# Sixteen context buffers, stack and key loads requested by the stage that uses them, and global maxima by halves, in a fused attention kernel

## The edit

The context buffer of the local stage gets 16 places for 4. The second quarter of the first group's stacks is no longer requested in `project` but first in `local_attention`. The keys of the last two head groups for the global stage are requested at the start of `global_attention` instead of the end of the stage before. There the scores tile is split in two halves, each with its own maximum, which are then combined; the matmul that makes the extra rows and its copy stand earlier in TensorE's and ScalarE's programs.

```diff
# project
-                    if QT < t <= 3 * QT:
+                    if QT < t <= 2 * QT:
                         first_stacks((t - 1) // QT - 1, (t - 1) % QT)
# local_attention
-        CR = 4
+        CR = 16
         cx = sb("cx", [P, CR, HG, HD])
...
                 v_group(0)
-                for q in range(NQ // 2, NQ):
+                for q in range(1, NQ):
...
                 sp.wait_ge(x_done, N)
-                for k in range(len(COMBOS)):
-                    load_stack(sp, kst[:, 1, :, :], kq[:, 1, heads_of(2), :, :], 1, T, HALF, g.glo_in[2], [k])
-                for k in range(len(COMBOS)):
-                    load_stack(sp, qst[:, 1, :, :], kq[:, 1, heads_of(3), :, :], 1, T, 0, g.glo_in[3], [k])
                 for s in cx_out:
                     sp.wait_ge(s, 16 * N // CR)
# global_attention
+        nhalf = sb("nhalf", [P, NG * PAIRS, HALVES])
-        psS = pb("psS", [P, T])
+        psS = [pb(f"psS{b}", [P, T // HALVES]) for b in range(HALVES)]
...
             def _(sp):
+                kq = g.qk_dram.rearrange("i (m h d) t -> i m h d t", m=2, d=HD)
+                for hg in (2, 3):
+                    load_stack(sp, keys(hg), kq[:, 1, hg * HG:(hg + 1) * HG, :, :], 1, T, 0, g.glo_in[hg])
...
                 def largest(m):
-                    dve.wait_ge(scored, m + 1)
-                    dve.tensor_reduce(out=nmax[:, m:m + 1], in_=psS[:, :], axis=AX.X, op=ALU.max,
-                                      negate=True).then_inc(maxed, 1)
+                    for b in range(HALVES):
+                        dve.wait_ge(scored, HALVES * m + b + 1)
+                        dve.tensor_reduce(out=nhalf[:, m, b:b + 1], in_=psS[b][:, :], axis=AX.X, op=ALU.max,
+                                          negate=True).then_inc(half_maxed, 1)
+                    dve.wait_ge(half_maxed, HALVES * (m + 1))
+                    dve.tensor_tensor(nmax[:, m:m + 1], nhalf[:, m, 0:1], nhalf[:, m, 1:2], ALU.min).then_inc(maxed, 1)
...
             def _(act):
+                rows(0)
                 for hg in range(NG):
                     for s in range(PAIRS):
+                        if s:
+                            rows(hg * PAIRS + s)
...
+                    if hg + 1 < NG:
+                        rows((hg + 1) * PAIRS)
                     act.wait_ge(pv_done, hg + 1)
...
             def _(pe):
                 def scores(hg, s):
-                    if m:
-                        pe.wait_ge(maxed, m)
-                    for k in range(T // 512):
+                    for b in range(HALVES):
+                        if m:
+                            pe.wait_ge(half_maxed, HALVES * (m - 1) + b + 1)
+                        for k in range(2):
...
+                        mm.then_inc(scored, 1)
                 def rows(hg, s):
-                    if s and hg:
-                        pe.wait_ge(cx_ready, hg)
+                    if m > PAIRS:
+                        pe.wait_ge(cx_ready, hg if s else hg - 1)
...
                 scores(0, 0)
                 scores(0, 1)
+                rows(0, 0)
                 for hg in range(NG):
-                    rows(hg, 0)
                     transposed(hg, 0, 0)
                     transposed(hg, 0, 1)
                     if hg:
                         turn(hg - 1)
                     transposed(hg, 1, 0)
                     transposed(hg, 1, 1)
+                    rows(hg, 1)
                     if hg + 1 < NG:
                         scores(hg + 1, 0)
-                    rows(hg, 1)
                     transposed(hg, 2, 0)
                     transposed(hg, 2, 1)
                     transposed(hg, 3, 0)
                     transposed(hg, 3, 1)
                     if hg + 1 < NG:
                         scores(hg + 1, 1)
+                        rows(hg + 1, 0)
                     values(hg)
```

More of the change, by code:

```diff
@@ L853, in global_attention @@
         swapped = [sem(f"swapped{hg}") for hg in range(NG)]
-        ends_out = sem("ends_out")
+        ends_out, half_maxed = sem("ends_out"), sem("half_maxed")
         def keys(hg):
@@ L931, in _, with rows @@
             def _(act):
+                def rows(m):
+                    act.wait_ge(rows_done, m + 1)
+                    act.activation(gst[PADROW:KALL, 2 * m:2 * m + 2, :],
+                                   psM[PADROW:KALL, 0:P].rearrange("p (h n) -> p h n", n=SLOTS),
+                                   ACT.Copy).then_inc(rows_copied, 1)
+                rows(0)
                 for hg in range(NG):
                     for s in range(PAIRS):
[L934 to L938, removed]
+                        if s:
+                            rows(hg * PAIRS + s)
                         for h in range(2 * s, 2 * s + 2):
@@ L956, in scores @@
                         pe.wait_ge(g.glo_in[hg], 16 * len(COMBOS))
-                    if m:
-                        pe.wait_ge(maxed, m)
-                    for k in range(T // 512):
[L960 to L964, removed]
+                    for b in range(HALVES):
+                        if m:
+                            pe.wait_ge(half_maxed, HALVES * (m - 1) + b + 1)
+                        for k in range(2):
+                            for h in range(2):
+                                at = b * (T // HALVES) + k * 512
+                                mm = pe.matmul(psS[b][h * SLOTS:(h + 1) * SLOTS, k * 512:(k + 1) * 512],
+                                               gst[0:KS, 2 * m + h, :], keys(hg)[0:KS, 2 * s + h, at:at + 512],
+                                               start=True, stop=True)
+                        mm.then_inc(scored, 1)
                 def rows(hg, s):
```

## The computation

```python
q = _split_heads(hidden_states @ Wq + bq)
k = _split_heads(hidden_states @ Wk + bk)
v = _split_heads(hidden_states @ Wv + bv)
ctx = _local_attention(q, k, v)      # blocks of 128 queries, each over 256 keys
idx = _global_index(q)               # first, last, and 62 tokens of largest query norm, per head
qg = jnp.take_along_axis(q, idx[..., None], axis=-2)
g_scores = jnp.einsum('nhqd,nhkd->nhqk', qg, k) / math.sqrt(d)
g_probs = jax.nn.softmax(g_scores, axis=-1)
g_ctx = jnp.einsum('nhqk,nhkd->nhqd', g_probs, v)
ctx = ctx.at[bn, bh, idx].set(g_ctx)
```

## Baseline

| | |
|---|---|
| time, median of 3 runs | 1451.25 us (1446.64 to 1452.29) |
| the profiled execution's own time | 1447.58 us |
| its span | 1445.9 us |
| mean granted TensorE clock | 0.925 |
| busy: TensorE / VectorE / ScalarE / GpSimd | 1200.4 / 773.8 / 596.5 / 284.4 us |
| first request of projection's successor / first local scores / last local context | 87.35 / 88.08 / 263.31 us |
| scores matmuls of the global stage, first and last start | 272.2, 308.1 us |
| busy share of the transfer engines, fourth slice of 40 (108 to 145 us) | 8 tenths |
| stack load of 256 KB / 64 KB, median from issue to landing | 4.5 / 2.3 us |
| value load of 1,088 KB / context store of 32 KB, the same | 8.8 / 2.7 us |

### Its profile

How to read it: one execution, slowest core, us unless ns; L and a number is a source line. 1 busy time by engine, 2 the same in 40 slices (tenths; PEclk the granted TensorE clock), 3 DMA queues, 4 the chain that set the end, 5 groups by cost and what they waited for, 6 DMA issues and landing times. The chain is left out here.

```text
span 1445.9 us, 23123 instructions
## 1 busy us (share of the span) xinstructions
PE 1200.4 (83%) x8647; PEld 724.8 (50%) x8648; DVE 773.8 (54%) x1423; ACT 596.5 (41%) x984; POOL 284.4 (20%) x403
## 2 busy tenths in 40 slices
PE   6965899572999999468895778777769999999998
PEld 5833566351555666223342444444447455555557
DVE  5764877335331111269698788888866931111114
ACT  2443788343311222164786666666634311111112
POOL 5620273051160000212000233333320000000000
PEclk9976999685899999778997999999989999999999
DMA  4768444307710111320300111111133200000001
GB/s 146 233 183 195 103 106 113 94 5 276 259 59 19 44 44 44 109 87 10 55 0 19 40 36 36 43 36 44 36 87 98 64 0 0 0 1 0 0 0 58
DMA packets 100340, 100.67 MB, mean 70 GB/s; under 512 B 27998, under 2 KB 81790, under 8 KB 100238
## 3 DMA queue, kind: packets, MB, share of 16 engines
q1 hardware_dynamic: 97166, 94.93, 22.9%
q0 software_dynamic: 3072, 4.36, 1.1%
HBM read 69.58 MB, written 29.28 MB: 68 GB/s over the span
## 5 line engine op out<-in xcount | busy, mean ns | idle before, releaser
L2184 DVE SCALAR_TENSOR_TENSOR y<-y,sc_CBm 128x1024 f32<-128x1024 f32 x86 | 125.7, 1478 | 33.6 <-ACT y L2246 33.3
L2705 ACT ACTIVATE tl_gelu<-tl_G 128x512 f32<-128x512 f32 x64 | 38.2, 597 | 248.1 <-PE tl_U L2756 248.1
L2281 PE MATMUL sc_D<-x 128*128 128x512 bf16 x256 | 77.2, 384 | 66.3 <-ACT y L2246 36.2
L2756 PE MATMUL tl_U<-tl_xT,tl_w1T 128*128 128x512 f32 x256 | 120.3, 592 | 0.0
L2756 PE MATMUL tl_G<-tl_xT,tl_w1T 128*128 128x512 f32 x256 | 120.3, 592 | 0.0
L1995 PE MATMUL si_B<-si_xnT,si_wT 128*128 128x512 f32 x256 | 115.4, 611 | 5.0 <-ACT ss_z L1926 4.4
L2558 DVE SCALAR_TENSOR_TENSOR ss_z<-tl_gelu,tl_U 128x512 f32<-128x512 f32 x32 | 22.0, 687 | 136.9 <-ACT tl_gelu L2705 136.9
L2246 ACT ACTIVATE y<-sc_D 128x1024 f32<-128x1024 f32 x86 | 85.3, 1036 | 7.3 <-PE sc_Yd L2326 7.1
L648 DVE TENSOR_REDUCE loc_nmax<-loc_psS 128x2 f32<-128x512 f32 (+1 forms) x128 | 79.6, 663 | 11.3 <-PE loc_psS L767 11.1
L1995 PEld LDWEIGHTS si_B<-si_xnT,si_wT 128*128 128x128 f32 x256 | 49.4, 196 | 71.7 <-issue 60.4
L1510 PE MATMUL ex_bank<-ex_wgu,ex_xnT 128*128 x184 | 82.9, 593 | 0.6 <-ACT ex_xnT L1395 0.6
(11 more groups left out here) (367 smaller groups left out, 2377.6 us busy)
## 6 DMA issues: line engine op xcount, KB each, us to landing
ex_wgu<-in_L_ffn_gate_up_proj SPq DMA_DIRECT2D x8, 1024.0 KB, 14.0
qst<-rest_qk SPq DMA_DIRECT2D x30, 256.0 KB, 4.5
kst<-rest_qk SPq DMA_DIRECT2D x30, 256.0 KB, 4.4
rest_qk<-proj_parts SPq DMA_DIRECT2D x24, 256.0 KB, 3.3
vall<-rest_v SPq DMA_DIRECT2D x4, 1088.0 KB, 8.8
rest_v<-proj_vrow SPq DMA_DIRECT2D x16, 256.0 KB, 2.2
ex_wd<-in_L_ffn_down_proj SPq DMA_DIRECT2D x8, 512.0 KB, 12.3
sc_gain<-rest_rep SPq DMA_DIRECT2D x16, 256.0 KB
```

Of the source, the lines that this page charges most:

```text
L2184: dve.scalar_tensor_tensor(out=EX[n % ER], in0=EX[n % ER], scalar=1.0, in1=CBm[:, u, s % 2, s // 2, :].unsqueeze(1).to_broadcast([P, GV, P ...
L2281: mm = pe.matmul(D0[n % 2][:, k, :], dl[:, c % 2, s, :], dm[:, n % DR, 4 * k:4 * k + 4, :], start=True, stop=True)
L2705: act.activation(gelu[:, n % 2, :], G[n % 2][:, :], ACT.Gelu_apprx_tanh).then_inc(gelu_ready, 1)
L2756: mm = pe.matmul(bank[:, :], w1T[:, i, c, j * P:(j + 1) * P], xT[:, q % 2, c, :], start=(c == 0), stop=(c == CT - 1))
```

## Timing with the edit

New time over old: 0.9902, so faster.

The changed kernel takes 1435.43 us (median of 4 runs, 1433.61 to 1437.75), the one before 1450.2 us beside it: ratio 0.9902, 95% interval 0.9876 to 0.9927, so 14.2 us or 1.0% faster. The profiled execution has a span of 1433.1 us for 1445.9, and a mean granted TensorE clock of 0.931 for 0.925.

What follows compares the result with a forecast made beforehand. Projection, local and global attention bound the kernel in a row by their own chains; later stages only shift. -12 - 3 + 6 - 5.5 - 2 = -16.5 gave 1435 us, 1424 to 1447 in 8 cases of 10; faster 0.80.

Steps and rivals of the forecast that it cites:

- Context buffers, forecast -12: Local stage, fourth slice: some 14 us of VectorE idle time above the next slice's; sixteen buffers take 12 us back.
- The rival: Fourth slice's idle time is transfer bandwidth, not buffers: nothing comes back there, block 3 waits 14 us, 1454 us; no own chance.
- an earlier end of the projection: Projection: without the second quarter's twelve requests before SyncE's last parts, it ends 3 us earlier.
- a later block 3: Local stage: block 3 can be scored some 13 us after the start, its maxima ran at 7.4; cost about 6 us.
- net of +3: Second quarter's move: the sum's terms -3 for the projection's end and +6 for block 3 in the local stage.
- Key requests, forecast -5.5: Boundary to the global stage: without twelve key requests its first matmul starts near 266.5 instead of 272.18, 5.5 us less.
- the 4 us that the forecast had left in: Boundary to the global stage: only the last store's landing is still waited for, so the stage starts near 266.5.
- The global stage, forecast -2: Global stage: halves shorten the start by 2 us, earlier row matmuls give 3 more, waits for GpSimd's splits leave net 2 less.
- The warning in the forecast: Global stage: GpSimd's splits stand behind the previous group's scatters until 299.94; TensorE will wait for them ahead of the values.

## Afterwards

### Why the total was forecast well and its terms less so

The change makes the kernel 14.2 us faster (ratio 0.9902, interval 0.9876 to 0.9927), and two of its parts do that. Sixteen context buffers for four, alone in the kernel before, gave 8.9 us (ratio 0.9939). The requests for the last global keys, moved out of the end of the local stage, gave 7.1 us alone (0.9951). The second quarter's move costs 4.2 us alone (1.0029), and the changes inside the global stage do nothing that could be measured (1.0003, within 3 us either way).

**The total.** The forecast was 1435 us, 16.5 less than the 1451.25 before, against 1435.43 measured and 14.2 us less by the ratio (10.6 to 18.0 by its interval). That the two times lie 0.4 us apart is in part luck: the kernel before took 1450.2 us when timed beside the change. In the profile the local stage ends 6.0 us earlier, the gap behind it is 6.7 us shorter and the global stage 0.6 us shorter, 13.3 us for the 16.5.

**Context buffers, forecast -12.** The reading was right: the idle time of VectorE in the fourth slice (108 to 145 us) was its wait for the stores of contexts four blocks back, 17.0 us in all. With the buffers alone these waits are gone and the local stage ends 11.8 us earlier. The rival, that the slice was short of transfer bandwidth, is out. What the forecast left out is what VectorE would wait for next. With the buffers alone it waits 6.5 us for the candidates of the second search, which SyncE also loads; in the changed kernel the store waits give back 17.0 us, and this new one of 8.6 us ends at 143.80, when the candidates arrive. That follows from when SyncE gets to them, 140.20: from the stage's start on it is issuing or held at a store behind a value load. Asked for by ScalarE at 127.37 instead, the candidates were there in time, the local stage ended 6.0 us earlier and the kernel took 1428.29 us (1427.13 to 1430.28). The Trainium skill, in DMA: Bandwidth & Descriptors, section Issuing engines are not separate DMA queues, says that requests from several engines run on the same transfer engines and that spreading them saves only the time the sequencer takes to start them, usually small beside the transfer. Here the four requests took 3.06 us of ScalarE for 2.49 of SyncE, so starting them became no cheaper; what was saved is their place in SyncE's program, 12.8 us earlier, and that was worth 6.0 us of the stage.

**The second quarter, forecast -3 for an earlier end of the projection and +6 for a later block 3.** Both sizes were right as read locally: the stage starts 3.7 us earlier, and the maxima of block 4 start 16.4 us after the stage's first request instead of 10.2 (100.05 less 83.68, 97.53 less 87.35), 6.2 us later. The local bookkeeping closes: -3.7 + 6.2 - 17.0 + 8.6 = -5.9, measured -6.0. But neither of the two terms is the price. What counts is that SyncE comes 4 us later to everything behind: first store at 118.46 for 114.46. The wait for block 3 is spent in time that VectorE would have spent waiting anyway: with four buffers, VectorE's long wait ended 9.0 to 9.1 us after SyncE's first store in every kernel, whether block 3 had been late or not. This is the step of the forecast that had the wrong mechanism; that its net of +3 came near is luck. Alone, the move made the kernel 4.2 us slower (2.3 to 6.2 by the interval); taking it back out of the changed kernel brought the first global matmul 4.3 us earlier, with a total of 1433.22 us, where the intervals overlap. Alone, the buffers and this move shift the end of the local stage by -11.8 and +3.9 us, together -7.9, where the changed kernel has -6.0 and the forecast -9. Whether the two interact is not shown: three traces whose local stage runs the same program (before, key requests alone, global stage alone) end it at 262.53, 263.50 and 264.23.

**Key requests, forecast -5.5.** Right, a little small: TensorE's idle time at the boundary falls from 9.34 to 2.62 us, 6.7 us, and the landing of the last stores took less of it than the 4 us that the forecast had left in. Nothing came back, the keys are not waited for.

**The global stage, forecast -2.** Mis-sized: it is 0.6 us shorter in the trace and the part alone gives nothing. The warning in the forecast held: TensorE waits 1.76 and 1.77 us for GpSimd's splits, which stand behind the scatters, ahead of the values. What was gained until the first context (it is ready 18.6 us after the stage's first matmul for 21.1, VectorE's last product at 277.98 less 259.41 and 293.26 less 272.18) is 2.5 us; most of it is gone at the stage's end, and the two waits, 3.5 us together, are the likely place, which was not tried by itself.

The errors did not cancel in full: the buffers and the quarter together gave 6.0 us where 9 were forecast and the global stage 0.6 for 2, against 6.7 for 5.5 at the boundary, which leaves 3.2 us too much in the forecast. What remains between 13.4 us at that point of the profile and the 14.2 of the median is within the interval.

### What to carry to other kernels

An engine that issues transfers in program order is a resource like any other: list when it reaches each request, and price an added request by what it delays behind it (here twelve requests, 7.6 us of issue against a start 3.7 us earlier), not by its own landing. When a wait is removed, look for the next thing the same engine will wait for, and see whose program sets its time; if that one has no gap, the gain stops there. Requests at the end of a stage whose data is needed long after should stand behind the boundary.

### What the runs showed of the hardware

A 32 KB store, which SyncE issues in 0.32 us at the median, holds it for 7.4 to 8.8 us if it stands right behind a value load of 1,088 KB that itself was issued in 0.43 us and followed a row of 256 KB stack loads; behind the next two value loads it took 3.3 to 4.5 us. It was so in every kernel here. The product that the first of these stores takes had been ready for 11 us or more, and the transfer engines were full: VectorE's busy time, clock, the engines' share and GB/s in stretches of the changed kernel are

```profile
108.00:116.00 8.00, 7.79 (x21) 1.00 0.63 156
116.00:120.00 4.00, 3.93 (x10) 1.00 1.02 222
120.00:124.00 4.00, 3.86 (x12) 1.00 1.06 224
124.00:128.00 4.00, 3.90 (x13) 1.00 1.06 237
```

That SyncE waits there for room behind transfers already requested is what the lines suggest; it was not tried by itself. ScalarE's four requests at 127.37, in the middle of that, took 3.06 us in all and landed after 5.2 to 5.9 us; SyncE's at 140.20 in the changed kernel, behind it, landed after 1.7 to 2.1.

TensorE was idle for only 2.6 us at the boundary in place of 9.3, and yet it did not keep its clock. By stretches of 4 us of the changed kernel (from:to, length, TensorE's busy us and matmuls, granted clock, share of the transfer engines, GB/s):

```profile
259.00:263.00 4.00, 3.06 (x16) 0.61 0.49 129
263.00:267.00 4.00, 3.29 (x40) 0.50 0.89 219
267.00:271.00 4.00, 3.65 (x39) 0.50 1.02 218
271.00:275.00 4.00, 4.00 (x85) 0.50 1.03 220
275.00:279.00 4.00, 3.45 (x108) 0.76 0.04 8
279.00:283.00 4.00, 3.36 (x51) 1.00 0.12 7
```

It fell to the lower level, 1.2 GHz, about half a us after the stage's first matmul and stayed there until about 276.9 us, 17.5 us into the stage, with TensorE busy 3.1 to 4.0 of each 4 us. In the kernel before, behind 9.3 us of idle time, it was at that level until about 290.5, 18.4 us into the stage, so the shorter gap hardly changed this. Near the end of the stage it fell again in both, at 314.4 before and at 300.8 in the changed kernel, for some 7 us. With the quarter back, the same code came back to full clock after 15.3 us but fell three times more, from 280.6, 290.9 and 301.1. Two of its stretches:

```profile
279.00:283.00 4.00, 2.89 (x120) 0.70 0.07 6
...
291.00:295.00 4.00, 3.08 (x114) 0.50 0.07 6
```

Its global stage took 62.3 us, from 255.09 to 317.40, for 60.5 in the changed kernel, which is where 1.8 of its 4.3 us were lost; it spent some 29 us of the stage at the lower level for 24. Why the clock fell at these places and not at the same ones stays open: it was not tried.
